# Fills ahead of the projections, and one product per tile for the turned one-hot and the gatings

**Trace summary.** One profiled execution on the slowest core, in us unless ns is written; L12 is line 12 of the kernel. 1 busy time (PEld: TensorE's weight loads), 2 busy tenths in 40 slices (PEclk: granted clock), 3 DMA queues, 4 the chain that ended last, 5 costly groups with the idle time before them and its releaser, 6 DMA issues. The chain is left out here.

```text
span 104.8 us, 4010 instructions; the slowest of 8 cores (104.5 to 104.8 us)
## 1 busy us (share of the span) xinstructions
PE 94.3 (90%) x1611; PEld 79.9 (76%) x1611; DVE 76.6 (73%) x267; ACT 53.2 (51%) x123; POOL 35.8 (34%) x90
## 2 busy tenths in 40 slices
PE   0289799989999999999999988899999999999980
PEld 0267498956998668688989744789999999999940
DVE  4882949899976298796356599849689898898141
ACT  4173638371566825547899529743243234432600
POOL 6060061886045620222039756100312404314300
PEclk9999999999999999999999999999999999999999
DMA  2876000002204285233525500003999440000001
GB/s 41 225 171 216 0 6 0 0 3 47 84 6 125 25 226 137 27 115 120 131 61 160 160 1 0 0 9 66 177 155 335 176 114 18 6 0 0 9 0 50
DMA packets 4346, 8.40 MB, mean 80 GB/s; under 512 B 612, under 2 KB 1124, under 8 KB 4328
## 3 DMA queue, kind: packets, MB, share of 16 engines
q1 hardware_dynamic: 4184, 8.13, 29.6%
q10 hardware_dynamic: 144, 0.01, 0.1%
HBM read 8.00 MB, written 0.14 MB: 78 GB/s over the span
## 5 line engine op out<-in xcount | busy, mean ns | idle before, releaser
L1229 DVE TENSOR_REDUCE maxima<-bank 128x1 f32<-128x384 f32 (+3 forms) x44 | 25.7, 635 | 6.9 <-PE bank L749 6.7
L561 ACT ACTIVATE probs<-bank 128x512 f32<-128x512 f32 (+1 forms) x44 | 21.2, 570 | 11.0 <-PE bank L763 10.9
L434 POOL TENSOR_SCALAR_AFFINE_SELECT probs<-probs 128x512 f32<-128x512 f32 x15 | 9.4, 641 | 22.5 <-ACT probs L561 22.4
L745 PE MATMUL bank<-k_sets,q_pairs 32*128 32x256 f32 (+3 forms) x128 | 13.7, 461 | 1.2 <-ACT k_sets L541 0.8
L763 PE MATMUL bank<-q_pairs,k_sets 32*128 32x128 f32 x320 | 13.4, 284 | 0.0
L763 PEld LDWEIGHTS bank<-q_pairs,k_sets 32*128 32x128 f32 x320 | 11.3, 186 | 0.7 <-issue 0.4
L820 PE MATMUL bank<-probs,v_sb 128*32 128x128 f32 x320 | 10.2, 275 | 0.0
L511 POOL CAST y_parts<-y 128x64 bf16<-128x64 f32 x7 | 1.7, 238 | 24.4 <-DVE y L1433 24.4
L1066 PE MATMUL bank<-x_exp,weights 128*128 128x128 f32 x64 | 9.2, 287 | 0.3 <-ACT x_exp L663 0.3
L745 PEld LDWEIGHTS bank<-k_sets,q_pairs 32*128 32x128 f32 x128 | 7.0, 184 | 3.1 <-issue 2.6
L820 PEld LDWEIGHTS bank<-probs,v_sb 128*32 128x32 f32 x320 | 8.3, 110 | 1.2 <-DVE maxima L1229 0.4
(11 more groups left out here) (165 smaller groups left out, 177.8 us busy)
## 6 DMA issues: line engine op xcount, KB each, us to landing
weights<-in_expert_w SPq DMA_DIRECT2D x16, 320.0 KB, 3.2
aff_wide<-aff_kept SPq DMA_DIRECT2D x4, 256.0 KB, 6.9
rope_sb<-in_rope SPq DMA_DIRECT2D x2, 256.0 KB, 6.7
x_sb<-in_x SPq DMA_DIRECT2D x1, 256.0 KB, 3.7
attn_sb<-in_attn_w SPq DMA_DIRECT2D x1, 256.0 KB, 3.7
wmod_sb<-in_wmod SPq DMA_DIRECT2D x1, 256.0 KB, 6.8
wmod_sb<-in_wmod SPq DMA_DIRECT2D x1, 128.0 KB, 3.6
attn_sb<-in_attn_w SPq DMA_DIRECT2D x1, 128.0 KB, 6.6
```

The costliest lines, as they stand in the source:

```text
L434: last = pool.affine_select(out=w, in_=w, compare_op=ALU.is_ge, fill=0.0, base=0, pattern=[[0, RT], [1, 128]], channel_multiplier=-1)
L561: act.activation(probs[:, slot_of(u), i, 0:width(u)], bank[:, bank_of("exp", u, i), 0:width(u)], ACT.Exp, scale=SCALE).then_inc(free[bank_ ...
L745: last = pe.matmul(at[:, n, :], q_pairs[rt, j // 2, t * 128:(t + 1) * 128], k_sets[rt, j, 0:128 * (t + 1)], start=(n == 0), stop=False)
L1229: dve.tensor_reduce(to, scores, AX.X, ALU.max).then_inc(free[bank_of("max", u, i)], 1)
```

**Starting point.**

| | before |
|---|---|
| time, median of 3 runs | 106.6 us (106.49 to 106.61) |
| the profiled execution's own time | 106.64 us |
| its span | 104.8 us (cores 104.5 to 104.8) |
| PE busy | 94.3 us (90%) |
| DVE busy | 76.6 us (73%) |
| ACT busy | 53.2 us (51%) |
| POOL busy | 35.8 us (34%) |
| 80 to 90 us: PE, DVE, ACT busy | 10.00, 9.23, 4.33 us |

**Reference program.**

```python
x = x + ga * attention(layernorm(x) * (1 + ca) + sa)       # S 512, D 128, 16 heads of 8
h = layernorm(x) * (1 + cb) + sb
affinity = softmax(h @ gate_w.T)                           # S x 8
gating, idx = top_k(affinity.T, 128)                       # per expert
y = (silu(x_in @ w_gate.T) * (x_in @ w_up.T)) @ w_down.T   # x_in = h[idx], inner width 512
x = x + gb * zeros.at[idx].add(gating[..., None] * y)
```

**Modification.** At the start VectorE writes a tile of ones (blank_b), and TensorE multiplies it with itself eight times before the identity and x are there. The transposes of x and of its normalised form are put in another order, with smaller fills between them; two fills stand before the first scores. ScalarE's copy of the turned x goes behind the modulation. In the expert stage GpSimd prepares a tile (turning) that holds, for each token tile and each group of four experts, 12 columns of affinity parts and a 128x128 identity. One product per tile of the one-hot with it gives the turned one-hot and the three parts of the gating, for three of the tiles; the fourth keeps a product of 3 columns and a transpose. ScalarE takes all of it out of bank 6, with the sum of the gating in an accumulating activation.

```diff
+FOUR = E // 2 * PARTS
+TURNING = FOUR + 128
+LAST_GATING = (T - 1) * TURNING
+LAST_TURNED = LAST_GATING + 4
...
+            pool.tensor_copy(turning[:, :, :, FOUR:TURNING].rearrange("p t f n -> p (t f) n"),
+                             ident_b[:, :].unsqueeze(1).to_broadcast([128, 2 * T, 128])).then_inc(turning_ready, 1)
...
-            when_full(act, "xt", 0)
-            act.copy(x_t[:, :, :].rearrange("p t n -> p (t n)"), bank[:, bank_of("xt", 0), :]).then_inc(free[bank_of("xt", 0)], 1)
             act.wait_ge(mod_ready, 1)
             when_read(act, "modulation", 0)
             for half, columns in enumerate(HALVES):
                 when_full(act, "xn", half)
                 act.activation(h_t[:, columns], bank[:, bank_of("xn", half), 0:S // 2], ACT.Identity,
                                bias=modulate[:, 0, 0:1], scale=modulate[:, 0, 1:2]).then_inc(free[bank_of("xn", half)], 1)
+
+            when_full(act, "xt", 0)
+            act.copy(x_t[:, :, :].rearrange("p t n -> p (t n)"), bank[:, bank_of("xt", 0), :]).then_inc(free[bank_of("xt", 0)], 1)
...
-                act.copy(turned_to, bank[:, 6, 0:S // 2].bitcast(BF16)).then_inc(onehot_t_ready, 1)
+                first = FOUR - e % (E // 2) * PARTS
+                by_tile = bank[:, 6:8, :].rearrange("p k n -> p (k n)")[:, 0:T * TURNING].rearrange("p (t n) -> p t n", t=T)
+                act.copy(turned_to[:, 0:S - 128].rearrange("p (t n) -> p t n", t=T - 1), by_tile[:, 0:T - 1, first:first + 128])
+                act.copy(turned_to[:, S - 128:S],
+                         bank[:, 6, LAST_TURNED:LAST_TURNED + 64].bitcast(BF16)).then_inc(onehot_t_ready, 1)
+                act.activation(gating_terms[:, :, :], by_tile[:, :, 0:PARTS], ACT.Identity,
+                               accum_out=gating[:, e, :]).then_inc(gating_ready, 1)
...
+            def fill(n, columns=512, k=0):
+
+                for _ in range(n):
+                    pe.matmul(bank[:, k, 0:columns], blank_b[:, :],
+                              blank_b[:, :].unsqueeze(1).to_broadcast([128, columns // 128, 128]), start=True, stop=True)
+
+            pe.wait_ge(fill_ready, 1)
+            fill(8)
             pe.wait_ge(ident_ready, 2)
-            warm_up(WARM_UP[0])
...
             pe.wait_ge(in_x, 16)
-            for t in range(T):
-                last = pe.transpose(tiles_of(bank_of("xt", 0))[:, t, :], x_sb[:, t, :], ident)
-            last.then_inc(full[bank_of("xt", 0)], 1)
-
+            turn_x(0)
+            turn_x(1)
+            turn_x(2)
             pe.wait_ge(in_mod, 16)
             pe.wait_ge(sc_ready, 1)
-            modulation(0, bank_of("modulation", 0), 0).then_inc(full[bank_of("modulation", 0)], 1)
...
+            for k in range(2):
+                last = pe.matmul(bank[:, bank_of("modulation", 0), k:k + 1], wmod_sb[:, k * D:(k + 1) * D], sc[:, :],
+                                 start=True, stop=True)
+                if k == 0:
+                    fill(1, 384)
+            last.then_inc(full[bank_of("modulation", 0)], 1)
+            fill(1, 384)
+            turn_xn(0)
+            turn_xn(1).then_inc(full[bank_of("xn", 0)], 1)
+            turn_x(3).then_inc(full[bank_of("xt", 0)], 1)
+            turn_xn(2)
+            turn_xn(3).then_inc(full[bank_of("xn", 1)], 1)
+            fill(1, 128)
...
+            fill(2, 512, bank_of("xn", 0))
             pe.wait_ge(in_bits, 16)
             pe.wait_ge(k_ready, 2)
             pe.wait_ge(q_ready, 1)
...
-                turned = bank[:, 6, 0:S // 2].bitcast(BF16)
-                for t in range(T):
-                    last = pe.transpose(turned[:, t * 128:(t + 1) * 128], onehot[:, e % 2, t, :], ident_b[:, :])
-                last.then_inc(onehot_turned, 1)
-                if e:
-                    pe.wait_ge(gating_ready, e)
-                if e >= 2:
-                    pe.wait_ge(y_ready_e, e - 1)
-                for t in range(T):
-                    last = pe.matmul(bank[:, 5, HALF:HALF + PARTS], onehot[:, e % 2, t, :],
-                                     aff_parts[:, t, e, :], start=(t == 0), stop=(t == T - 1))
-                last.then_inc(gating_summed, 1)
+                four, n = divmod(e, E // 2)
+                for t in range(T - 1):
+                    pe.matmul(bank[:, 6, t * TURNING:(t + 1) * TURNING - n * PARTS], onehot[:, e % 2, t, :],
+                              turning[:, t, four, n * PARTS:TURNING], start=True, stop=True)
+                pe.matmul(bank[:, 6, LAST_GATING:LAST_GATING + PARTS], onehot[:, e % 2, T - 1, :],
+                          turning[:, T - 1, four, n * PARTS:(n + 1) * PARTS], start=True, stop=True)
+                pe.transpose(bank[:, 6, LAST_TURNED:LAST_TURNED + 64].bitcast(BF16), onehot[:, e % 2, T - 1, :],
+                             ident_b[:, :]).then_inc(onehot_turned, 1)
...
+            dve.memset(blank_b[:, :], 1.0).then_inc(fill_ready, 1)
             dve.memset(maxima[:, :, :], 0.0).then_inc(blanks, 1)
...
-                dve.tensor_reduce(gating[:, e, :], bank[:, 5, HALF:HALF + PARTS].unsqueeze(1),
-                                  AX.X, ALU.add).then_inc(gating_ready, 1)
```

More of the change, by code:

```diff
@@ L56 @@
 ROTATING = 8
-WARM_UP = (0,)
 EARLY = 2
@@ L177, in build @@
         ones_b = sb("ones_b", [128, 1], BF16)
+        blank_b = sb("blank_b", [128, 128], BF16)
         minus_half = sb("minus_half", [128, T])
@@ L221, in build @@
         aff_rest = sb("aff_rest", [128, T, E])
-        aff_parts = sb("aff_parts", [128, T, E, PARTS], BF16)
-        own_parts = sb("own_parts", [E * PARTS, E], BF16)
-        aff_rows = sb("aff_rows", [E * PARTS, S], BF16)
+        turning = sb("turning", [128, T, 2, TURNING], BF16)
+        gating_terms = sb("gating_terms", [128, T, PARTS])
+        own_parts = sb("own_parts", [WIDE * PARTS, WIDE], BF16)
+        aff_rows = sb("aff_rows", [WIDE * PARTS, S], BF16)
         aff_whole = sb("aff_whole", [E, S])
@@ L253, in build @@
         free = [sem(f"free{k}") for k in range(ROTATING)]
-        consts_zeroed, ident_ready, consts, blanks = (sem(n) for n in (
-            "consts_zeroed", "ident_ready", "consts", "blanks"))
+        turning_ready = sem("turning_ready")
+        consts_zeroed, ident_ready, consts, blanks, fill_ready = (sem(n) for n in (
+            "consts_zeroed", "ident_ready", "consts", "blanks", "fill_ready"))
         sc_ready, mod_ready, gate_steps, wo_ready = (sem(n) for n in (
@@ L278, in build @@
             "early_spread", "early_beats", "early_fixed", "early_below"))
-        gathered, onehot_turned, gating_summed, gating_ready, x_exp_ready, onehot_t_ready = (sem(n) for n in (
-            "gathered", "onehot_turned", "gating_summed", "gating_ready", "x_exp_ready", "onehot_t_ready"))
+        gathered, onehot_turned, gating_ready, x_exp_ready, onehot_t_ready = (sem(n) for n in (
+            "gathered", "onehot_turned", "gating_ready", "x_exp_ready", "onehot_t_ready"))
         gate_full, up_full, silu_done, inner_done = (sem(n) for n in (
@@ L372, in _ @@
                                    pattern=[[-1, 128]], channel_multiplier=1).then_inc(ident_ready, 1)
+            pool.wait_ge(ident_ready, 2)
             pool.memset(minus_half[:, :], -0.5).then_inc(consts, 1)
@@ L388, in _ @@
             pool.affine_select(out=own_parts[:, :], in_=own_parts[:, :], compare_op=ALU.is_ge, fill=0.0, base=0,
-                               pattern=[[-PARTS, E]], channel_multiplier=1).then_inc(own_steps, 1)
+                               pattern=[[-PARTS, WIDE]], channel_multiplier=1).then_inc(own_steps, 1)
             pool.wait_ge(own_steps, 2)
             pool.affine_select(out=own_parts[:, :], in_=own_parts[:, :], compare_op=ALU.is_ge, fill=0.0,
-                               base=PARTS - 1, pattern=[[PARTS, E]], channel_multiplier=-1).then_inc(own_steps, 1)
+                               base=PARTS - 1, pattern=[[PARTS, WIDE]], channel_multiplier=-1).then_inc(own_steps, 1)
             def rotate_late(which):
@@ L466, in split_affinity @@
                 pool.wait_ge(aff_ready, 3)
-                pool.tensor_copy(aff_parts[:, :, :, 0], affinity[:, :, :]).then_inc(apart, 1)
+                parts = turning[:, :, :, 0:FOUR].rearrange("p t f (e n) -> p t f e n", n=PARTS)
+                whole = affinity[:, :, :].rearrange("p t (f e) -> p t f e", f=2)
+                rest = aff_rest[:, :, :].rearrange("p t (f e) -> p t f e", f=2)
+                pool.tensor_copy(parts[:, :, :, :, 0], whole).then_inc(apart, 1)
                 pool.wait_ge(apart, 1)
-                pool.tensor_tensor(aff_rest[:, :, :], affinity[:, :, :], aff_parts[:, :, :, 0], ALU.subtract).then_inc(apart, 1)
+                pool.tensor_tensor(rest, whole, parts[:, :, :, :, 0], ALU.subtract).then_inc(apart, 1)
                 pool.wait_ge(apart, 2)
-                pool.tensor_copy(aff_parts[:, :, :, 1], aff_rest[:, :, :]).then_inc(apart, 1)
+                pool.tensor_copy(parts[:, :, :, :, 1], rest).then_inc(apart, 1)
```

(47 more changed lines are left out.)

**After the run.** About level: a run takes 0.48% less time than it did.

The changed kernel took 106.22 us in the median of 20 executions (105.61 to 106.94), the kernel before 106.69 us beside it (106.49 to 107.45). The ratio is 0.9952, with a 95% interval of 0.9934 to 0.9969: faster by 0.5%, where 1.4% was forecast. Executions in which the cores of a die ran several per cent longer at a lower clock are left out throughout. The profiled execution took 105.97 us with a span of 103.7 us; the span was 104.8 us before.

What follows compares the result with a forecast made beforehand. The prediction took a dependent sequence with slow TensorE to pace the start, TensorE to be busy nearly throughout to 65 us, and an unbroken TensorE chain in the expert stage: 106.6 - 1.2 - 0.3 = 105.1 us, between 104.4 and 105.9 us.

Steps and rivals of the forecast that it cites:

- TensorE runs slowly at the start: Start, up to the first scores: fills bring TensorE to full speed before the transposes of the normalised tiles, worth 1.4 us together.
- the 0.3 us of it that was put down to the transposes: Start: the transposes of the normalised tiles run faster on a TensorE already at full speed, about 0.3 us.
- TensorE is busy nearly throughout from there to 65 us: From the start to 65 us: everything behind moves with TensorE, so 1.2 us of the start's 1.4 us is kept.
- the faster query side: Start, query projections and rotation: 0.3 us gained, since VectorE then needs 0.42 us for each product.
- the loss of the speed in the gaps: Start: fills don't hold the speed through gaps; with 0.3 us delays and slower experts, 107.3 us; slower by over 0.2%: 0.06.
- The expert stage saves 0.05 us an expert: Expert stage, chain on TensorE: turning the one-hot and its gating fall to about 0.25 us, saving 0.4 us in eight experts.
- less 0.1 us: Expert stage: 0.1 us taken back where ScalarE's queue is tight, ahead of first expert's spread and last expert's silu.

**Why the prediction was wrong.**

The main cause of the 0.5% is that a gain of 1.17 us on the middle one of the eight cores is met by two losses of 0.36 and 0.34 us that lie outside what one core's trace shows: the slowest core stands further from the middle one, and more time lies outside the span. A third part was missing on every core: the start gave 0.94 us where 1.2 us was counted. Together these are 0.96 of the 1.0 us by which the forecast of 1.5 us missed.

- *TensorE runs slowly at the start, and the fills make it fast before the transposes of the normalised tiles, worth 1.4 us up to the first scores.* Right in the total, on most cores. The middle start of the first scores went from 13.23 to 11.90 us, 1.33 us. But the 0.3 us of it that was put down to the transposes wasn't there: the projections started at 7.96 us before and after on most cores, because VectorE first writes the tile of ones and had the first normalised tile 0.15 us later. Without fills the middle core's span was 104.55 us instead of 103.47 us, so taking them out costs 1.08 us. The Trainium skill ("TensorE: Matmul & The Clock Gate", part 1, on the HAM clock gate) says that the engine starts at 1.2 GHz when cold and goes to 2.4 GHz once busy. The traces agree with the two levels: the twelve parts of the projections took 2.83 us on one core and 4.51 us on its neighbour, whose granted clock was 0.50 for most of them.
- *TensorE is busy nearly throughout from there to 65 us, so everything behind moves with it, and 1.2 us is kept.* This is the step that failed, and it failed twice. First, a second path sets the pace between the first scores and 22 us: ScalarE scales the rotated keys and copies the second half of the tokens, GpSimd rotates them and pairs their queries, and TensorE's next scores wait for that. This path begins behind the key projections and gains nothing from the faster query side; it moved by 0.94 us, and so did the first gather of the expert stage (middle start 65.37 instead of 66.31 us). This is read from the traces of all eight cores and wasn't tried by itself. Secondly, the gain holds for the middle core and not for the slowest of eight. 18 of 160 cores had a mean granted clock of 0.98 after the change, in 12 of 20 executions, and none of 392 before; each is 0.9 us longer, and one is enough. In those 12 executions the slowest core was 0.89 us above the middle one, in the other eight 0.36 us, against 0.32 us before. A trace of such a core, in a kernel with the same start, shows the way: it ran its two fills of 384 columns in 0.32 us each, stood idle for 0.78 us until the first normalised tile, and had its granted clock at 0.50 from 8.4 to 11.7 us, during the projections; its scores started at 13.07 us, the neighbour's at 11.89 us. With all fills but the first eight taken out, 36 of 80 cores had the low clock, so the small ones do keep some of the falls away. The length of the idle time doesn't decide alone: four cores with the same start kept their clock after 0.94 to 1.18 us. What decides, and whether other fills would end the falls, stays open. The prediction named the loss of the speed in the gaps as the way to a slower kernel, but as all or nothing and not as something that strikes one core in nine.
- *The expert stage saves 0.05 us an expert, 0.4 us in all, less 0.1 us.* Right within 0.04 us. One expert went from 0.30 to 0.26 us of TensorE's time, and the way from the first gather to the last operation on the result became 0.26 us shorter, against 0.3 us forecast.
- *Nothing was said of the time outside the span,* and the sum, which takes the gains off 106.6 us, puts its change at nothing. It went from 1.78 to 2.12 us. The change leaves VectorE 7 profiled instructions fewer (267 to 260) and TensorE 11 matmuls fewer (1611 to 1600: the turned product takes 24 out, the fills put 13 in); the last blocks of instructions were then fetched behind the span: one or two packets there instead of none. Without the fills TensorE's program was shorter still, with three packets on most cores and 2.78 us. Idle instructions at the end of both programs, 12 and 28 of them, brought it back to 1.77 us without the fills and to 1.74 us with them. The Trainium skill ("Runtime: NRT & Kernel Launch", on instruction fetch mechanics) says that the engines' instructions are fetched in blocks of 16 KiB, ahead and in sequence, and that the cost is mostly hidden. Here it was hidden in every run without a packet behind the span, and 0.4 to 1.0 us came back when the late packets went. Which engine each packet belongs to is inferred from what the additions moved.

That the middle core's total of 1.17 us comes close to the 1.2 us counted for the start is chance: it is 0.94 us of the start and 0.26 us of the expert stage, less a few hundredths.

**What to carry to other kernels.**

On several cores the time is that of the slowest, so a gain that depends on the state of a clock has to be judged by how many cores keep it, from the span and clock of every core in many executions. When a stage gets faster, follow every path that leaves it: the first operation behind it had 1.33 us here, the path over two other engines 0.94 us, and the later operation got only the smaller. Fills that are sized against a slow engine end earlier on one that has already become fast, and what follows is then not the same on every core. And when the time moves less than the span, subtract the two: a few instructions more or less at the end of a program can decide whether its last block is fetched within the kernel or behind it.

**What the runs showed of the hardware.**

- The granted clock stands at 1.00 in the profile while the engine, not yet fast, runs at about half pace: a core with a clock of 1.00 throughout took 0.85 us for three transposes that took 0.49 us on another core in the same execution. Only a later fall is shown (0.50, which is 1.2 GHz, from 8.4 to 11.7 us on one core). The durations are the safer witness.
- The time outside the span was 1.78 us on average for the kernel before, with no packet of instructions behind the span. In the changed kernel it was 2.12 to 2.35 us in 14 of 20 executions and 1.71 to 1.98 us in the other six. In profiled executions it was 2.27 and 2.09 us with one or two packets on a core, 2.31 us with one or none, and 3.01 us with three on most cores; so one late packet cost no less there than two.
- A dozen memsets and 28 small matmuls behind the last useful instructions shortened a kernel by 0.5 us (107.57 to 107.07 us).
- TensorE can stand still for 0.6 to 0.9 us in the middle of a group of products with nothing in the profile that it waits for: three cores did so, in the profiled executions of the two kernels with fills and instructions added at the end, at the same line each time, and none in the profiled executions of the kernel before and of the changed one. The cause is open.
